# Side-by-side matmuls in strips of TensorE's array: two routers and a small attention in a four-layer kernel

**Profile.** One profiled execution on the slowest core, in us unless ns is written; L12 is line 12 of the kernel. 1 busy time (PEld: TensorE's weight loads), 2 busy tenths in 40 slices (PEclk: granted clock), 3 DMA queues, 4 the chain that ended last, 5 costly groups with the idle time before them and its releaser, 6 DMA issues. The chain is left out here.

```text
span 1949.2 us, 30637 instructions
## 1 busy us (share of the span) xinstructions
PE 1621.0 (83%) x10659; PEld 1079.1 (55%) x10662; DVE 1039.4 (53%) x2717; ACT 851.6 (44%) x1771; POOL 527.2 (27%) x564
## 2 busy tenths in 40 slices
PE   6999549782569968894899999999999973999994
PEld 2233238561246555673456656746756673888883
DVE  6543464557764155336586377378456536444443
ACT  2767203033512111231577277367557611555551
POOL 2000100001251007342337108206504505233321
PEclk8999866895889969997899999999999975999997
DMA  3000200201070103686213104203302213677785
GB/s 124 1 1 1 68 11 1 86 1 45 1 251 23 38 24 104 197 250 207 80 40 131 48 1 139 80 1 105 125 1 70 81 47 103 219 239 239 230 232 169
DMA packets 90977, 185.91 MB, mean 95 GB/s; under 512 B 10560, under 2 KB 56512, under 8 KB 90504
## 3 DMA queue, kind: packets, MB, share of 16 engines
q1 hardware_dynamic: 73320, 125.85, 19.9%
q0 software_dynamic: 17536, 58.51, 8.9%
HBM read 146.01 MB, written 44.40 MB: 98 GB/s over the span
## 5 line engine op out<-in xcount | busy, mean ns | idle before, releaser
L3452 ACT ACTIVATE l3x_prob<-l3x_biased,l3x_neg_max 128x512 f32<-128x512 f32 x256 | 183.8, 721 | 39.3 <-DVE l3x_neg_max L3548 35.7
L3548 DVE CUSTOM_DVE_ANT_0 l3x_biased<-ps,l3x_mask 128x512 f32<-128x512 f32 x256 | 173.4, 681 | 13.6 <-PE ps L3326 6.8
L2907 PE MATMUL ps<-l3f_x_hi,l3f_w 128*128 128x256 f16 x1012 | 171.5, 274 | 3.8 <-DVE l3f_x_lo L3034 2.4
L402 ACT ACTIVATE l0x_prob<-ps 128x1024 f32<-128x1024 f32 x128 | 122.6, 1027 | 80.1 <-PE ps L347 80.0
L3336 PE MATMUL ps<-ident,l3x_prob 128*128 128x128 f32 x1024 | 142.0, 282 | 1.1 <-ACT l3x_prob L3452 1.0
L2907 PE MATMUL ps<-l3f_x_lo,l3f_w 128*128 128x256 f16 x506 | 138.8, 274 | 0.0
L3461 ACT ACTIVATE l3x_probT<-ps 128x512 f32<-128x512 f32 x192 | 112.1, 586 | 42.2 <-PE ps L3336 42.2
L3352 PE MATMUL ps<-l3x_probT,l3x_v 128*64 128x256 f32 x1024 | 124.6, 385 | 5.0 <-ACT l3x_probT L3461 5.0
L3336 PEld LDWEIGHTS ps<-ident,l3x_prob 128*128 128x128 f32 x1024 | 111.3, 142 | 27.8 <-issue 21.2
L3023 DVE TENSOR_TENSOR l3f_h<-l3f_silu,ps 128x256 f32<-128x256 f32 x115 | 48.4, 421 | 141.0 <-ACT l3f_silu L2972 140.9
L2907 PEld LDWEIGHTS ps<-l3f_x_hi,l3f_w 128*128 128x128 f16 x1012 | 99.6, 98 | 18.8 <-issue 4.4
(11 more groups left out here) (611 smaller groups left out, 3669.8 us busy)
## 6 DMA issues: line engine op xcount, KB each, us to landing
l3f_w<-l3f_parts SPq DMA_DIRECT2D x23, 1408.0 KB, 6.8
l3f_w<-l3f_parts SPq DMA_DIRECT2D x23, 768.0 KB, 6.3
l3x_raw<-in_l3f_weights POOLq DMA_DIRECT2D x32, 544.0 KB, 4.0
l3f_parts<-l3x_raw_parts POOLq DMA_DIRECT2D x32, 544.0 KB, 3.2
l2f_w<-in_l2f_w SPq DMA_DIRECT2D x46, 256.0 KB, 3.1
xs_rows<-in_blank_rows SPq DMA_DIRECT2D x1, 5934.0 KB, 25.3
l2f_xs<-xs_rows SPq DMA_DIRECT2D x23, 258.0 KB, 3.3
l2f_y_in<-y_rows SPq DMA_DIRECT2D x8, 512.0 KB, 7.0
```

The lines of the kernel that those rows point to most:

```text
L402: nc.scalar.activation(prob[:, n % KEPT, 2 * h:2 * h + 2, :], ps[:, bank:bank + 2, :], ACT.Sigmoid, scale=0.25).then_inc(prob_ready, 1)
L2907: last = nc.tensor.matmul(ps[:, f % RING, g * N:(g + 1) * N], w13[:, i, part, c * 2 * F + at:c * 2 * F + at + P], x[:, i, c, :], start=(n ...
L3452: nc.scalar.activation(prob[:, unit % 4, :], biased[:, unit % 4, :], ACT.Exp, scale=-1.0, bias=neg_max[:, u // 4, u % 4:u % 4 + 1], accum_ ...
L3548: V.tensor_tensor_reduce(out=biased[:, unit % 4, :], in0=ps[:, u % 3, :], in1=mask[:, u % 8 // 2, :], scale=-1.0, scalar=3.0e38, op0=ALU.a ...
```

**Starting point.**

| what | value |
|---|---|
| median of 3 runs | 1949.66 us (1947.86 to 1950.64) |
| the profiled execution: its own time | 1950.97 us |
| its span, first to last instruction | 1949.2 us |
| mean granted TensorE clock | 0.898 |
| PE busy | 1621.0 us (83%) |
| PEld busy | 1079.1 us (55%) |
| DVE busy | 1039.4 us (53%) |
| ACT busy | 851.6 us (44%) |
| POOL busy | 527.2 us (27%) |

**Computes.**

```
k = int(CAP * s)                      # 64 of 512
topv, topi = jax.lax.top_k(weights, k)
sel_idx = jnp.sort(topi[:, :k - 1], axis=1)
x_sel = x[bidx, sel_idx]
...
sc = jnp.einsum('bhqd,bhkd->bhqk', q, kk) / np.sqrt(hd)     # 16 heads of 16 features
a = jax.nn.softmax(sc + m_sel[:, None], axis=-1)
o = jnp.einsum('bhqk,bhkd->bhqd', a, v).transpose(0, 2, 1, 3).reshape(b, kc, d) @ wo
```

```
logits = x @ w_router.T               # 2048 tokens x 8 experts
probs = jax.nn.softmax(logits, axis=-1)
expert_weight, expert_idx = jax.lax.top_k(probs, 2)
```

**Modification.** In l0f the 8 visits are grouped otherwise: visit n takes tile `n // 4` and head group `g = n % 4`, that is four neighbouring heads, one in each row strip. All 16 score matmuls of a tile are now issued in one block, with the strip as the inner loop, and VectorE's visit reads a quarter of each of the four banks 2 to 5. The scores of the second tile come behind the transposes of visit 1 and wait for "minus3".

In the router the matrix, filled up with zeros to 32 columns, becomes the stationary side, and 512 tokens of `xT` move past it. Batch b uses column strip b and writes rows `32 * b` to `32 * b + 31` of bank 4: two matmuls in a batch. Bank 4 then holds [expert, token]; ScalarE copies it, TensorE transposes it in four pieces into bank 3, and VectorE reads it there. POOL fills the matrix with zeros ahead of SP's transfer.

```diff
@@ -561,8 +561,8 @@
         PE = (["w_rows", "slot_cols", "gather"] + [f"pickT{b}" for b in range(B)] + ["hT", "q", "k", "v", "mask0", "mask1", "bias",
-              "qT", "kT"] + [f"scores{n}" for n in range(4)]
-              + sum([[f"probT{n}"] + [f"scores{n + 4}"] * (n + 4 < GROUPS) + [f"av{n - 1}"] * (n > 0) for n in range(GROUPS)], [])
+              "qT", "kT", "scores0"]
+              + sum([[f"probT{n}"] + ["scores1"] * (n == 1) + [f"av{n - 1}"] * (n > 0) for n in range(GROUPS)], [])
@@ -695,23 +695,23 @@
 
-            def scores(n):
-                t, r = divmod(n, 4)
+            def scores(t):
                 if t:
-                    ve_s.wait(pe, f"minus{r}")
+                    ve_s.wait(pe, "minus3")
                 for g in range(HG):
-                    last = nc.tensor.matmul(ps[:, 2 + r, g * P:(g + 1) * P],
-                                            qT[r * STRIP:(r + 1) * STRIP, g, t * P:(t + 1) * P],
-                                            kT[r * STRIP:(r + 1) * STRIP, g, t * P:(t + 1) * P], start=True, stop=True,
-                                            tile_position=(r * STRIP, 0))
-                pe_s.done(last, f"scores{n}")
+                    for r in range(4):
+                        last = nc.tensor.matmul(ps[:, 2 + r, g * P:(g + 1) * P],
+                                                qT[r * STRIP:(r + 1) * STRIP, g, t * P:(t + 1) * P],
+                                                kT[r * STRIP:(r + 1) * STRIP, g, t * P:(t + 1) * P], start=True, stop=True,
+                                                tile_position=(r * STRIP, 0))
+                pe_s.done(last, f"scores{t}")
 
             def weigh(n):
-                t, r = divmod(n, 4)
+                t, g = divmod(n, 4)
                 ve_s.wait(pe, f"probT{n}")
-                for g in range(HG):
+                for r in range(4):
                     h = g * HG + r
-                    last = nc.tensor.matmul(ps[:, 6 + t, h * HD:(h + 1) * HD], probT[:, n, g, :], v[:, t, h * HD:(h + 1) * HD],
+                    last = nc.tensor.matmul(ps[:, 6 + t, h * HD:(h + 1) * HD], probT[:, n, r, :], v[:, t, h * HD:(h + 1) * HD],
@@ -719,8 +719,7 @@
             ve_s.wait(pe, "bias")
-            for n in range(4):
-                scores(n)
+            scores(0)
@@ -728,8 +727,8 @@
                 pe_s.done(last, f"probT{n}")
-                if n + 4 < GROUPS:
-                    scores(n + 4)
+                if n == 1:
+                    scores(1)
@@ -894,9 +893,9 @@
             def biased(n):
-                t, r = divmod(n, 4)
-                pe_s.wait(dve, f"scores{n}")
-                link(V.scalar_tensor_tensor(out=prob[:, n, :, :], in0=ps[:, 2 + r, :].rearrange("p (g s) -> p g s", g=HG),
+                t, g = divmod(n, 4)
+                pe_s.wait(dve, f"scores{t}")
+                link(V.scalar_tensor_tensor(out=prob[:, n, :, :], in0=ps[:, 2:6, g * P:(g + 1) * P],
@@ -915,7 +914,7 @@
                                               ps[:, 6 + t, 0:D].rearrange("p (g r d) -> p g r d", g=HG, r=HG),
-                                              inv[:, t * 4:t * 4 + 4, :].rearrange("p r g -> p g r").unsqueeze(3).to_broadcast(
+                                              inv[:, t * 4:t * 4 + 4, :].unsqueeze(3).to_broadcast(
@@ -1941,13 +1940,16 @@
 
+    STRIP = 32
+
...
         self.xT = st.sb("xT", [P, B, DC, S])
-        self.w = st.sb("w_router", [P, DC, 8])
+        self.w = st.sb("w_router", [P, DC, self.STRIP])
+        self.by_expert = st.sb("by_expert", [P, S])
@@ -1956,12 +1958,16 @@
         self.turned, self.xT_ready, self.logits_full = st.sem("xn_turned"), st.sem("xn_turned_kept"), st.sem("logits_full")
+        self.blank, self.strips_full, self.strips_kept = st.sem("router_blank"), st.sem("strips_full"), st.sem("strips_kept")
         self.centred, self.exp_done = st.sem("centred"), st.sem("exp_done")
 
     def sync(self, sp):
-        sp.dma_start(self.w[:], self.core.dram[self.w_name].rearrange("(c p) n -> p c n", p=P)).then_inc(self.w_in, 16)
+        sp.wait_ge(self.blank, 1)
+        sp.dma_start(self.w[:, :, 0:8], self.core.dram[self.w_name].rearrange("(c p) n -> p c n", p=P)).then_inc(self.w_in, 16)
 
     def pool(self, pool):
+        self.nc.gpsimd.memset(self.w[:], 0.0).then_inc(self.blank, 1)
+        pool.wait_ge(self.blank, 1)
@@ -1981,11 +1987,10 @@
             pe.wait_ge(self.xT_ready, (b + 1) * DC)
-            for j in range(TT):
-                for c in range(DC):
-                    at = (b * TT + j) * 8
-                    last = nc.tensor.matmul(ps[:, 4, at:at + 8], self.xT[:, b, c, j * P:(j + 1) * P], self.w[:, c, :],
-                                            start=(c == 0), stop=(c == DC - 1))
+            at = b * self.STRIP
+            for c in range(DC):
+                last = nc.tensor.matmul(ps[at:at + self.STRIP, 4, :], self.w[:, c, :], self.xT[:, b, c, :],
+                                        start=(c == 0), stop=(c == DC - 1), tile_position=(0, at))
@@ -1994,6 +1999,10 @@
             last = score(b)
+        last.then_inc(self.strips_full, 1)
+        pe.wait_ge(self.strips_kept, 1)
+        for j in range(TT):
+            last = nc.tensor.transpose(ps[:, 3, j * P:(j + 1) * P], self.by_expert[:, j * P:(j + 1) * P], self.core.ident[:])
@@ -2002,6 +2011,8 @@
             nc.scalar.activation(self.xT[:, b, c, :], self.core.ps[:, b % 2 * 2 + c, :], ACT.Copy).then_inc(self.xT_ready, 1)
+        act.wait_ge(self.strips_full, 1)
+        nc.scalar.activation(self.by_expert[:], self.core.ps[:, 4, :], ACT.Copy).then_inc(self.strips_kept, 1)
@@ -2019,10 +2030,13 @@
         dve.wait_ge(self.logits_full, 1)
-        scores = ps[:, 4, 0:B * TT * 8].rearrange("p (t e) -> p t e", e=8)
-        link(V.tensor_reduce(self.top[:], scores, AX, ALU.max))
-        V.tensor_tensor(self.logits[:], scores, self.top[:].unsqueeze(2).to_broadcast(shape), ALU.subtract
-                        ).then_inc(self.centred, 1)
+        scores = ps[:, 3, :].rearrange("p (j b e) -> p j b e", j=TT, b=B)[:, :, :, 0:8]
+        link(V.tensor_reduce(self.top[:].rearrange("p (b j) -> p j b", b=B), scores, AX, ALU.max))
+        for b in range(B):
+            t = slice(b * TT, (b + 1) * TT)
+            last = V.tensor_tensor(self.logits[:, t, :], scores[:, :, b, :],
+                                   self.top[:, t].unsqueeze(2).to_broadcast([P, TT, 8]), ALU.subtract)
+        last.then_inc(self.centred, 1)
```

**Outcome.** The kernel now needs 0.86% less time.

The changed kernel takes 1932.96 us (median of 3, 1929.53 to 1935.22) where the kernel before took 1949.66: ratio 0.9914, 95% interval 0.9887 to 0.994. In another series of five it took 1930.62 beside 1947.21, ratio 0.9915 (0.9900 to 0.9929). The forecast was 1935.

What follows compares the result with a forecast made beforehand. TensorE at half clock was taken to bound the second stage and both routers. 4.3 + 2 x 5.3 = 14.9 us off the median of 1949.66 gave 1934.8, said as 1935; range 1931 to 1949.

Steps and rivals of the forecast that it cites:

- The clock in the routers: Both routers: column strips count as full work and lift the clock to 1.00; 5.3 us won in each.
- Each router's 5.5: Both routers, at full clock from the first batch's end: VectorE starts 5.5 us earlier, 5.3 won with the subtractions.
- The other terms of the router: Routers: batch at half clock 3.4 us, strip change 0.15, copy 0.60, subtractions 0.2 more, SP's load 0.5 later but hidden.
- The second stage: Layer 0's second stage: four row strips overlap, so the last division starts 4.5 us earlier, taken as 4.3.
- 7 x 2.45: Second stage: seven visits of transposes and values at 2.45 us each, behind the first value group.
- Rival 1: Routers: column strips do not lift the clock; only 3.3 us gained, 1946.4 us; chance 0.30.
- Rival 2: Routers: the clock rises but falls once between two batches, 1.7 us more in each, 1938.3 us; chance 0.09.
- Rival 3: Strips do not overlap: second stage ends 2.8 us later, each router loses 3.1, 1958.7 us; chance 0.05.
- Rival 4: Later stages give the shift back at other points of the clock, so no change; chance 0.04.
- The sum: Whole kernel: 4.3 from the second stage plus 2 x 5.3 from the routers, 14.9 us.

Runs made afterwards that it cites:

- the kernel with 32 rows: Changed kernel, but the router matmuls contract only 32 of the 128 rows: 1944.28 us beside 1947.72 for the kernel before, ratio 0.9980.
- that with 128 columns: Changed kernel, but router weights are 128 columns wide, zeros outside the batch's 8, no column strips: 1930.25 us beside 1947.21, ratio 0.9912.
- strip-after-strip scores: Changed kernel, but the second stage's score matmuls go strip after strip instead of side by side: 1937.65 us beside 1947.72, ratio 0.9950.

**Why the prediction was right.**

**The clock in the routers.** Right. "I take column strips as full work, since rows are what differs" was an argument from two stretches; the kernel with 32 rows and that with 128 columns, with the strip-after-strip scores beside them, now show both sides of it. I had the rise at the end of the first batch; it came 0.5 us behind it in the first router (695.04) and inside the first batch in the second, where that batch took 2.90 us in place of 3.62. Each router's 5.5 up to VectorE's maximum was therefore 4.98 and 5.96. The first router took 17.41 us here and 16.31 in the changed kernel run again, so the point of the rise is not the same in every execution, and that the two gains come out around 5.5 is in part luck.

**The other terms of the router.** Scores at half clock 3.62 us for the forecast 3.4; a change between transposes and strips 0.14 (1.02 - 0.88, at full clock) for 0.15; copy 0.60; subtractions +0.19 for +0.2; the last two batches overlap by 0.89 (3.60 - 2.71). All as forecast. SP's first transfer comes 0.31 us behind VectorE's first statistics (679.99 and 679.68) where it came 0.13 ahead of it (688.87 and 689.00): 0.44 later for the estimated 0.5, and nothing waits for it.

**The second stage.** The start of VectorE's fifth group was forecast 10.25 us behind the first scores and came at 10.28; the block of second scores took 2.09 for 2.07. The end was forecast at 29.85 and came at 29.19, so the gain was 5.13 and not 4.5. The mis-sized term is "7 x 2.45": behind the first values only six visits have transposes, the seventh is a value group alone, 1.73 in place of 2.45 (the last two groups, 3.43 us, stand together at 326.13). The sum then took 4.3 and not 4.5, for the clock's rise behind the stage; no row had this 0.2, and it didn't show, since the distance to the first router became shorter.

**The rivals.** Rival 1 (no rise) is what the 32 rows show, and it is not what the change does. Rival 2 (a fall between batches) did not come. The rule of the Trainium skill that was weighed there ("TensorE: Matmul & The Clock Gate", section on the PE-mode transpose) says that a transpose does not count as TensorE being busy in the same way. By the rows, 12.40 us of transposes and 8-column matmuls did not raise the clock, which agrees as far as such a mixture can, while sixteen transposes in a row, 1.90 us, did not lower it. Rival 3 (strips one after the other) is what the strip-after-strip order shows for the second stage, but its price was too high: it had 6.8 us for the second block and an end 2.8 later than before, and the run has 5.13 and an end 0.16 later. Rival 4 (later stages give it back) is not shown: 2.61 us were lost between the routers in this execution, 1.38 in the changed kernel run again, and in the kernel with 32 rows, whose routers gain nothing, the same distance grew by 2.00 (709.44 to 1577.52 us). So the loss doesn't go by the routers' gain. Why the distance differs stays open.

**The sum.** 14.9 was forecast; 16.07 less twice 0.19 is 15.69 at the edited places. The measured 16.6 to 16.7 has the rest from the distances between these places, which differ by up to 4 us between the runs, more than any single term was off. That the total comes so near the forecast is in part luck.

**What to carry to other kernels.**

Where a stretch that the end waits for is bound by TensorE at half clock, look at what streams there: turning the product round, so that the long side moves through all rows and the short side is the weights, can raise the clock without less work. Matmuls that use a part of the rows gain by lying side by side only if neighbours in the program stand in different strips. And in waits of TensorE, extra matmuls over all rows can be worth more than the new order there (in the second stage 8.4 us beside 5.1); after that, look for who becomes late, here VectorE.

**What was not expected of the hardware.**

In the second stage the row strips ran at 1.00 at first. In the kernel before the clock fell while strips still streamed (303.8 us); in the change it fell at 302.5, while TensorE, done with 1.17 us of scores, stood idle for 3.48 us. So the row strips are not shown to be what lets the clock fall there. With extra matmuls in the waits it did not fall at all between 302 and 350 us, and 8.4 us were won by adding work. A batch of scores in sixteen records of 128 columns, alone and at full clock, took 1.93 us where four of 512 take 1.90, although each loads its weights again.
